# Narrow attentions of a two-layer cross-attention kernel: values and ones apart for each head, context products with 64 weight columns, one eviction over all partitions

## The edit

The columns of v0 become one group of 34 per head (17 for each batch entry: 16 values and a one), where they were one group of 66 per pair of heads (33 per entry). A product takes the 64 probsT columns of one head as weights and writes that head's 64 partitions of bank C, so a quad has eight products in place of four. The two heads of a pair then have their results in the same columns, and VectorE's multiply into heads is one instruction over 128 partitions.

```diff
--- before.py
+++ after.py
@@ -56,7 +56,7 @@
 SELF, CROSS = 1, 2
 QUADS = KD * (T // P)
 HEAD_GROUPS = P // (2 * HD0)
-VW = 2 * HD0 + 1
+VW = HD0 + 1
 BANK = 512
 FILL_BANKS = 3
 BV_CHUNK = 2
@@ -281,7 +281,7 @@
         with ExitStack() as narrow:
             q0 = sb("q0", [P, KD, B, 2, SEQ], scope=narrow)
             k0 = sb("k0", [P, KD, HEAD_GROUPS, T], scope=narrow)
-            v0 = sb("v0", [P, NT, PAIRS, 2 * VW], scope=narrow)
+            v0 = sb("v0", [P, NT, NH, 2 * VW], scope=narrow)
             scores = [sb(f"scores_{n}", [P, BANK], scope=narrow) for n in range(QUADS)]
             probsT = [sb(f"probsT_{n}", [P, BANK], scope=narrow) for n in range(2)]
             heads = sb("heads", [P, B, P], scope=narrow)
@@ -718,10 +718,10 @@
                         dve.wait_ge(rows_loaded[1], DMA)
                     for b in range(2):
                         part = slice(b * SEQ, (b + 1) * SEQ)
-                        last = dve.tensor_tensor(v0[part, :, :, b * VW:b * VW + 2 * HD0],
-                                                 filled(st)[part, :].rearrange("p (t h n) -> p t h n", t=NT, n=2 * HD0),
-                                                 row(f"bv0{w}")[part, :].rearrange("p (h n) -> p h n", n=2 * HD0).unsqueeze(1)
-                                                 .to_broadcast([SEQ, NT, PAIRS, 2 * HD0]), ALU.add)
+                        last = dve.tensor_tensor(v0[part, :, :, b * VW:b * VW + HD0],
+                                                 filled(st)[part, :].rearrange("p (t h n) -> p t h n", t=NT, n=HD0),
+                                                 row(f"bv0{w}")[part, :].rearrange("p (h n) -> p h n", n=HD0).unsqueeze(1)
+                                                 .to_broadcast([SEQ, NT, NH, HD0]), ALU.add)
                     last.then_inc(dve_took.sem, 1)
                 elif kind == "S0":
                     w, j = key
@@ -748,13 +748,10 @@
                     dve.reciprocal(total0[:, :], o[:, :, VW - 1]).then_inc(total0_done.sem, 1)
                     dve.wait_ge(total0_done.sem, total0_done.after(st))
                     t, part = divmod(j, KD)
-                    for half in range(2):
-                        own = slice(half * SEQ, (half + 1) * SEQ)
-                        to = heads[own, 2 * t:2 * t + 2, part * SEQ:(part + 1) * SEQ].rearrange("p b (i n) -> p b i n", n=HD0)
-                        last = dve.tensor_tensor(to, o[own, :, half * HD0:(half + 1) * HD0].rearrange("p (b i) n -> p b i n", b=2),
-                                                 total0[own, :].rearrange("p (b i) -> p b i", b=2).unsqueeze(3).to_broadcast([SEQ, 2, HEAD_GROUPS, HD0]),
-                                                 ALU.mult)
-                    last.then_inc(heads_done.sem, 1)
+                    to = heads[:, 2 * t:2 * t + 2, part * SEQ:(part + 1) * SEQ].rearrange("p b (i n) -> p b i n", n=HD0)
+                    dve.tensor_tensor(to, o[:, :, 0:HD0].rearrange("p (b i) n -> p b i n", b=2),
+                                      total0[:, :].rearrange("p (b i) -> p b i", b=2).unsqueeze(3).to_broadcast([P, 2, HEAD_GROUPS, HD0]),
+                                      ALU.mult).then_inc(heads_done.sem, 1)
                 elif kind == "ctx0":
                     dve.wait_ge(ctx_hi.sem, ctx_hi.after(st))
                     dve.tensor_tensor(turned(ctxT[0][1], key[1]), by_head(filled(st)), turned(ctxT[0][0], key[1]).bitcast(F32), ALU.subtract)\
@@ -971,8 +968,11 @@
                         pe.wait_ge(heads_done.sem, heads_done.after(named("PE", "O0")[n - 1]))
                     t, part = divmod(j, KD)
                     for i in range(HEAD_GROUPS):
-                        last = pe.matmul(C[:, 0:2 * B * VW].rearrange("p (b i n) -> p b i n", b=2, n=VW)[:, :, i, :], probsT[j % 2][:, i * P:(i + 1) * P],
-                                         v0[:, t, part * HEAD_GROUPS + i, :].rearrange("p (b n) -> p b n", n=VW), start=True, stop=True)
+                        for e in range(2):
+                            own = slice(e * SEQ, (e + 1) * SEQ)
+                            last = pe.matmul(C[own, 0:2 * B * VW].rearrange("p (b i n) -> p b i n", b=2, n=VW)[:, :, i, :],
+                                             probsT[j % 2][:, i * P + e * SEQ:i * P + (e + 1) * SEQ],
+                                             v0[:, t, 2 * (part * HEAD_GROUPS + i) + e, :].rearrange("p (b n) -> p b n", n=VW), start=True, stop=True)
                     last.then_inc(O_full.sem, 1)
                 elif kind == "ctx0":
```

## The computation

```python
H = 256; NH = 16; HD = H // NH          # 16 elements per head
def attention(q, k, v, mask):
    scores = jnp.einsum('bhqd,bhkd->bhqk', q, k) / jnp.sqrt(jnp.float32(HD))
    scores = scores * mask - 10000.0 * (1.0 - mask)
    probs = jax.nn.softmax(scores, axis=-1)
    return jnp.einsum('bhqk,bhkd->bhqd', probs, v)
ln_out = layernorm(hidden_states, ln1_s, ln1_b)
q, k, v = jnp.split(ln_out @ w_qkv + b_qkv, 3, axis=-1)
ctx = merge_heads(attention(split_heads(q), split_heads(k), split_heads(v), ltor_mask))
x = hidden_states + ctx @ w_ao + b_ao
...     # the same with cross_mask, keys and values from encoder_states; then the MLP
```

## Where the time went without the edit

| | |
|---|---|
| median of 3 runs | 211.91 us (211.19 to 212.36) |
| the profiled execution | 211.76 us |
| its span on the slowest core | 209.6 us (cores 207.1 to 209.6) |
| PE busy | 197.3 us, 94% of the span |
| PEld busy | 186.9 us, 89% |
| DVE busy | 140.0 us, 67% |
| ACT busy | 133.6 us, 64% |
| POOL busy | 105.2 us, 50% |
| O0 products (L974) | 64 records, from 25.5 to 66.8 us |
| evictions into heads (L754) | 16, 282 to 295 ns each |

### Profiler output for the unedited kernel

The page is one execution under the profiler, slowest core; times in us unless marked ns, Lnnn a source line. Parts: engine busy times, 40 slices in busy tenths (PEclk is TensorE's granted clock), DMA queues, the critical chain, the costliest instruction groups (busy, mean ns, idle before and its releaser), DMA issues.

```text
span 209.6 us, 4364 instructions; the slowest of 8 cores (207.1 to 209.6 us)
## 1 busy us (share of the span) xinstructions
PE 197.3 (94%) x1702; PEld 186.9 (89%) x1702; DVE 140.0 (67%) x317; ACT 133.6 (64%) x263; POOL 105.2 (50%) x65
## 2 busy tenths in 40 slices
PE   7499997999989999999999999999999999989894
PEld 7497897989889989999999999998999999979894
DVE  2339996987895988874855547449574656637781
ACT  2324674485878279547787987778467896761830
POOL 3134775388444946469026480397903449005820
PEclk9769999999999999999999999999999999999999
DMA  5988996711377253876400504963632220200001
GB/s 97 295 199 174 220 322 160 224 38 50 133 267 254 60 195 148 298 154 168 139 0 3 200 5 163 277 210 117 188 103 106 99 100 3 100 0 3 0 5 50
DMA packets 9813, 27.91 MB, mean 133 GB/s; under 512 B 1184, under 2 KB 2496, under 8 KB 9792
## 3 DMA queue, kind: packets, MB, share of 16 engines
q1 hardware_dynamic: 9792, 27.62, 44.3%
HBM read 27.09 MB, written 0.52 MB: 132 GB/s over the span
## 4 chain that ended last, share of the span: by engine, by line
PE 80%; DVE 9%; ACT 3%; DMA 3%; POOL 2%; issue 1%; SPq 1%; DVEq 0%
PE fill L242 44%; PE acc L242 13%; PE C L1044 7%; PE S L1023 4%; DMA small_sb<-in_small 3%; PE PT L911 3%; PE S L952 2%; PE PT L1033 2%; PE C L974 1%; PE PT L962 1%; POOL ring_lo L492 1%; DVE S L732 1%; DVE S L734 1%; DVE peak L740 1%; DVE v L769 1%
## 5 line engine op out<-in xcount | busy, mean ns | idle before, releaser
L492 POOL TENSOR_TENSOR ring_lo<-stage,ring_hi 128x1024 fp32r<-128x1024 f32 (+1 forms) x38 | 91.7, 2426 | 66.7 <-ACT ring_hi L543 66.6
L543 ACT ACTIVATE ring_hi<-stage 128x1024 fp32r<-128x1024 f32 (+1 forms) x44 | 45.0, 1039 | 10.0 <-DMA stage<-in_w_units 9.2
L242 PE MATMUL fill<-hT_hi,ring_hi 128*128 128x256 f32 x108 | 32.5, 305 | 0.6 <-DVE hT_lo L686 0.6
L242 PE MATMUL fill<-hT_hi,ring_lo 128*128 128x256 f32 x108 | 30.6, 287 | 0.0
L242 PE MATMUL fill<-hT_lo,ring_hi 128*128 128x256 f32 x108 | 28.8, 285 | 0.0
L793 DVE SCALAR_TENSOR_TENSOR ctxT_lo<-C,small_sb,ctxT_hi 128x256 fp32r<-128x256 f32 x32 | 14.0, 478 | 17.7 <-ACT ctxT_hi L614 17.7
L242 PEld LDWEIGHTS fill<-hT_hi,ring_hi 128*128 128x128 f32 x108 | 21.1, 196 | 1.5 <-DVE hT_lo L686 0.9
L242 PEld LDWEIGHTS fill<-hT_hi,ring_lo 128*128 128x128 f32 x108 | 21.2, 196 | 0.0
L242 PEld LDWEIGHTS fill<-hT_lo,ring_hi 128*128 128x128 f32 x108 | 20.2, 195 | 0.0
L499 POOL TENSOR_TENSOR rstd<-mv,power 128x1 f32<-128x1 f32 x12 | 6.6, 556 | 25.6 <-DVE mv L646 25.3
L242 PE MATMUL fill<-c_hi,ring_hi 128*128 128x256 f32 x64 | 18.7, 293 | 0.6 <-DVE v L769 0.6
(11 more groups left out here) (130 smaller groups left out, 506.4 us busy)
## 6 DMA issues: line engine op xcount, KB each, us to landing
stage<-in_w_units SPq DMA_DIRECT2D x43, 512.0 KB, 4.7
bv_rel<-bv_scratch SPq DMA_DIRECT2D x8, 256.0 KB, 6.6
stage<-in_w_units SPq DMA_DIRECT2D x2, 256.0 KB, 6.2
rows_sb<-in_rows SPq DMA_DIRECT2D x1, 512.0 KB, 6.0
rows_sb<-in_rows SPq DMA_DIRECT2D x1, 384.0 KB, 9.3
x_sb<-in_x SPq DMA_DIRECT2D x1, 256.0 KB, 3.0
c_raw<-in_cT SPq DMA_DIRECT2D x1, 256.0 KB, 8.5
bv_scratch<-bv_raw SPq DMA_DIRECT2D x1, 256.0 KB, 4.5
```

What stands on the lines that cost most here:

```text
L242: done = pe.matmul(out, weights(a, part), moving(b, part), start=(first and n == 0), stop=(last and n == len(products) - 1))
L492: pool.tensor_tensor(lo, whole, hi.bitcast(F32), ALU.subtract).then_inc(unit_lo[False].sem, 1)
L543: act.activation(hi, whole, ACT.Copy).then_inc(unit_hi.sem, 1)
```

## Measured

New time over old: 0.9944, so faster.

The changed kernel took 210.31 us (median of 19 runs, 209.39 to 211.58) against 211.62 us for the kernel before in the same series (19 runs, 210.81 to 212.46). The ratio is 0.9944 (95% interval 0.9928 to 0.9959): faster by 0.56%, 1.2 us.

A forecast was written before the change was run, and what follows sets the result against it. It took the narrow attentions as bound by TensorE and VectorE in turn: 1.0 us from the products plus 0.9 from the evictions, 1.9, kept at 1.8. So 211.9 - 1.8 = 210.1 us, range 208.9 to 211.4.

The forecast's parts named there:

- The time and the direction: Whole kernel: 210.1 us from 211.9; chances 0.70 faster by over 0.5%, 0.24 within 0.5%, 0.06 slower by over 0.5%.
- The size of each operation: Narrow attentions: a quad's products fall from about 0.96 to at most 0.62 us; one eviction of two, 0.29 us, goes.
- The feared way: Context products: paired short products don't overlap, a quad takes 1.9 us, the kernel 213.0; slower by over 0.5%: chance 0.06.
- TensorE's term: Context products at three of eight quads on the chain of waits: 0.34 us saved at each, 1.0 us in all.
- VectorE's term: Eviction into heads at three other quads on the chain: one of two multiplies, 0.29 us, goes at each, 0.9 us.
- What was kept back for late weights: Places where a weight unit or its lower half, cast by GpSimd, comes last: sum cut from 1.9 to 1.8 us.

## Afterwards

### Why the prediction was right in its time, and where its sum was not

**The time and the direction: right.** 210.1 us was predicted and 210.31 us measured, a gain of 1.2 us where 1.8 was forecast. That the times lie within 0.2 us is partly luck: the forecast started from 211.9 us, the median of three runs, and the median of 19 is 211.62, from which 1.8 us would have given 209.8. The main cause is that both parts of the change shorten the path of the self attention by 0.9 us (27.13 to 26.23 us on the least disturbed cores), and VectorE's part alone shortens that of the cross attention, by up to 0.6 us and 0.35 us in the median. With the products changed alone the kernel was 0.5 us under the one before (210.92 us, ratio 0.9976), with the single eviction alone, in a kernel that leaves out the odd heads' own columns, 0.8 us (210.65 us, ratio 0.9961).

**The size of each operation: right within 0.04 us.** The prediction took a quad's products from the second layer's wide scores, which also load 64 weight columns, at most 0.62 us. On the chain they took 0.59 to 0.66 us against 0.84 to 1.11; from the start of a quad's first product to the end of its last it is 0.66 us against 1.00 to 1.11. The feared way, that 16 short records cost as much each as the 8 long ones, didn't come: 0.59 / 16 = 37 ns against 0.84 / 8 = 105 ns. For that way the prediction gave 213.0 us, but its own terms make 211.9 + 2.9 - 0.9 = 213.9; it took the other 0.9 us as absorbed in waits without a row for it. One eviction over 128 partitions took 291 ns, about what each of the two over 64 did.

**TensorE's term, 1.0 us for three places on the chain: mis-sized.** It was 0.5 us, all of it in the self attention (26.63 against 27.13 us with the products changed alone), where two of the three places lie. In the cross attention the new products alone left 26.11 us, against 26.12. There TensorE has to wait for a cast on VectorE (the lower half of a weight unit, the unit minus its rounded upper half), and that cast for three of the same kind on GpSimd. On 48 cores of six kernels, the old and the new among them, the transpose that follows the cross attention started 9.50 to 9.58 us behind the start of GpSimd's casts, so an earlier TensorE only made VectorE's cast longer: 1.7 to 2.1 us before, 1.7 to 2.4 after, 1.2 us with GpSimd idle. What starts GpSimd's casts is ScalarE's cast of the upper half: put one step later, behind the last eviction of transposed probabilities, it made the cross attention 26.92 us at the lowest, against 25.49. With VectorE's cast moved ahead, the narrow products took 0.3 us less than the wide ones from the last context products to the transpose (8.19 against 8.49 us at the lowest). That is no free way out: on three of the eight cores GpSimd's own row, held up by VectorE's cast, was then the last wait ahead of that transpose.

**VectorE's term, 0.9 us for three evictions: about right on a core whose weights are there.** Alone it gave 0.37 us in the self attention and 0.6 us in the cross attention (25.50 against 26.12). In the changed kernel the median core kept 0.35 of the 0.6 us, so 0.37, 0.35 and TensorE's 0.5 come to 1.2 us in place of 1.9. It works in the cross attention because ScalarE's last exponential comes earlier, then the upper half of the weight unit, and then GpSimd's start.

**What was kept back for late weights, 0.1 us: too little.** The prediction named this way of losing and put 0.1 us on it; it took about 0.3 us of VectorE's term, and the casts of lower halves took TensorE's term in the cross attention, another 0.3. ScalarE's wait for the transfer of the weight unit that it casts ahead of GpSimd's row, 28 to 78 us, on core 6 before:

```profile
...
ACT ring_hi L543 <- DMA stage<-in_w_units: 0.2, 1, 0.2
...
```

and on core 6 after (us in total, times, longest):

```profile
...
ACT ring_hi L543 <- DMA stage<-in_w_units: 1.9, 1, 1.9
...
```

Before, four cores waited there, for 0.2 to 0.6 us; after, all eight, for 0.2 to 2.0 us. The single eviction could save 0.6 us and saved 0.35 in the median. With ScalarE's exponential of one quad shortened by over a microsecond (the subtraction of the row's peak left out), the heads' transpose came 0.66 us earlier, ScalarE waited 0.5 to 1.9 us for that transfer on seven cores, and the kernel took the same (210.23 us): the attention now runs ahead of its neighbours' weights.

**What the chain of waits did not say.** On the slowest core before it goes on behind the last products (0.84 us at 66.25 us) like this (start us, us, engine, tile, line):

```profile
...
68.68 0.69 DVE v L769
69.37 1.95 DVE ring_lo L662
71.32 0.34 DVE ctxT_lo L760
...
```

It takes the cast for 1.95 us of work, led to by TensorE. The same instruction took 1.22 us elsewhere on that core, so 0.7 us of it were a wait for GpSimd that no semaphore shows, and what was before it on the chain had as much slack.

The Trainium skill, page "SBUF — State Buffer", section "Who interferes with whom", says that the port pair which VectorE and GpSimd share is an exclusive lock, and that a VectorE instruction with two SBUF inputs contends with a GpSimd instruction that reads SBUF. This case's trace agrees: both casts are subtractions of two SBUF tiles, VectorE's took 1.22 us alone and up to 3.4 us beside GpSimd's, and GpSimd's next one then took 3.4 us in place of 2.4.

### What to carry to other kernels

Products of which only half the weight columns serve each result are worth splitting: eight products of 64 columns in 0.59 to 0.66 us beat four of 128 in 0.84 to 1.11 us, and one eviction over all partitions costs what each half did. Before a saving on the chain is counted in full, look at what would be last without it: the next wait may end within 0.1 or 0.2 us (GpSimd's row here), and it may hang on another engine's work or on a transfer that doesn't move with the stage. Look out for VectorE's SBUF-to-SBUF casts that fall into GpSimd's: 1.22 us of work took up to 3.4 us here, and GpSimd's row 8.09 us in place of 7.11. Whether moving the cast pays isn't shown: the ratio was 0.9911 against 0.9944, but the intervals overlap, and the cross attention fell by only 0.13 us in the median.

### What the runs showed of the hardware

A VectorE cast that was asked for while GpSimd ran a row of casts got in between two of them, not at the end of the row: it ended 1.1 us behind the end of GpSimd's second (of its first, where it was asked for during that one), and GpSimd's three then took 8.09 us in place of 7.11. Its measured duration includes the wait, so the busy time of VectorE overstates the work. That the 48 distances from the start of GpSimd's row to the transpose behind the cross attention agree within 0.1 us, over kernels that differ in TensorE's, VectorE's and ScalarE's work, was not expected either.
